# Edge counts in pieces of up to eight chunks, and node degrees as a row that is folded and turned

## The diff under test

Counting: a unit is cut into pieces of up to eight chunks. VectorE waits once for the slots of a whole piece, makes its pairs of one-hots, and signals once; TensorE waits once a piece and signals once.

Degrees: a group's four matmuls of a one-hot with two columns of ones become one matmul with a column of ones as the weights and the group's 500 one-hot columns as the moving operand, which leaves a row of 4 x 125 partial degrees. In a dense tile one such matmul covers four blocks of counts. VectorE folds the row to 125 numbers, TensorE turns it into a column with a matmul of one row in the next position, and the maximum and the reciprocal move to the row chain.

```diff
+    PIECE = COUNT_HOT // 2
...
-        deg_sum = bank[7][0:T, 0:2]
+        deg_row = bank[7][0:1, 0:GC * T]
+        deg_col = bank[5][0:T, C:C + 1]
...  TensorE, count
-                for c in range(unit.at, unit.at + unit.chunks):
-                    lo, key = hot_slot(c)
-                    pe.wait_ge(s_hot, c + 1)
-                    m = pe.matmul(out, lo, key, start=(c == WINDOW_AT[unit.window]), stop=(c + 1 == WINDOW_AT[unit.window + 1]))
-                    m.then_inc(s_counts if c + 1 == WINDOW_AT[unit.window + 1] else s_hot_free, 1)
+                for piece in PIECES_OF[unit.number]:
+                    pe.wait_ge(s_hot, piece.number + 1)
+                    for c in range(piece.at, piece.at + piece.chunks):
+                        lo, key = hot_slot(c)
+                        m = pe.matmul(out, lo, key, start=(c == WINDOW_AT[unit.window]), stop=(c + 1 == WINDOW_AT[unit.window + 1]))
+                    m.then_inc(s_counts if piece.closes else s_hot_free, 1)
...  TensorE, visit
-                    d = pe.matmul(deg_sum, onehot_s, ones16[:], start=False, stop=False, skip_group_check=True)
+                d = pe.matmul(deg_row, ones16[:, 0:1], part(hot_bytes, HOT, SLOT_HOT, hot, 0, SLOT_HOT).bitcast(F16),
+                              start=False, stop=False, skip_group_check=True)
...  TensorE, position
+            def turn_degrees(n):
+                pe.wait_ge(s_deg, n)
+                pe.matmul(deg_col, row_deg[0:1, 0:T], ones[0:1, 0:1], start=True, stop=True).then_inc(s_degc, 1)
...
-                    pe.wait_ge(s_deg, n)
+                    turn_degrees(n)
...
-                            pe.matmul(deg_sum, counts16[:, b, :], ones16[0:T, :], start=False, stop=False, skip_group_check=True)
+                            if b % GC == GC - 1 or b == NT - 1:
+                                first = b // GC * GC
+                                pe.matmul(deg_row[:, 0:(b + 1 - first) * T].rearrange("p (a t) -> p a t", t=T), ones16[0:T, 0:1],
+                                          counts16[:, first:b + 1, :], start=False, stop=False, skip_group_check=True)
...  VectorE, count
-                for u in range(unit.chunks):
-                    c, at = unit.at + u, unit.number % STAGED
-                    lo, key = hot_slot(c)
-                    if c >= COUNT_HOT:
-                        free(c - COUNT_HOT)
-                    dve.tensor_scalar(lo, iota[:, 0:T], lo_staged[:, at, u:u + 1], None, ALU.is_equal)
-                    dve.tensor_scalar(key, iota[:, 0:KEYS], key_staged[:, at, u:u + 1], None, ALU.is_equal).then_inc(s_hot, 1)
+                for piece in PIECES_OF[unit.number]:
+                    if piece.at + piece.chunks > COUNT_HOT:
+                        free(piece.at + piece.chunks - 1 - COUNT_HOT)
+                    for c in range(piece.at, piece.at + piece.chunks):
+                        at, u = unit.number % STAGED, c - unit.at
+                        lo, key = hot_slot(c)
+                        dve.tensor_scalar(lo, iota[:, 0:T], lo_staged[:, at, u:u + 1], None, ALU.is_equal)
+                        last = dve.tensor_scalar(key, iota[:, 0:KEYS], key_staged[:, at, u:u + 1], None, ALU.is_equal)
+                    last.then_inc(s_hot, 1)
...  VectorE, row_chain
-                st.after(STEPS_B - 1)
+                dve.wait_ge(s_degc, n + 1)
+                a = st.mark(dve.tensor_scalar(col["deg"][:], deg_col, 1.0, None, ALU.max))
+                st.after(a)
+                a = st.mark(dve.reciprocal(col["rdeg"][:], col["deg"][:]))
+                st.after(a)
...  VectorE, end of a position
-                dve.tensor_scalar(col["deg"][:], deg_sum[:, 0:1], 1.0, None, ALU.max).then_inc(s_deg, 1)
+                dve.tensor_reduce(row_deg[:], deg_row.rearrange("p (a t) -> p t a", t=T), AX_X, ALU.add).then_inc(s_deg, 1)
                 c = st.mark(dve.tensor_copy(junk, total[:, 0:C]))
-                dve.wait_ge(s_deg, one)
-                b = st.mark(dve.reciprocal(col["rdeg"][:], col["deg"][:]))
```

More of the change, by code:

```diff
@@ L127, in build @@
             UNITS.append(Unit(len(UNITS), w, offset, held, WINDOW_AT[w] + offset, offset == 0, offset + held == chunks))
+    Piece = namedtuple("Piece", "number at chunks closes")
+    PIECES = []
+    for unit in UNITS:
+        for offset in range(0, unit.chunks, PIECE):
+            held = min(PIECE, unit.chunks - offset)
+            PIECES.append(Piece(len(PIECES), unit.at + offset, held, unit.last and offset + held == unit.chunks))
+    PIECES_OF = [[piece for piece in PIECES if unit.at <= piece.at < unit.at + unit.chunks] for unit in UNITS]
     Spot = namedtuple("Spot", "dense tile units since")
@@ L366, in build @@
             "rstd", "deg", "rdeg", "w", "cnt", "pos", "sgn", "goal", "bit", "thr", "need")}
+        row_deg = sb("row_deg", [1, T])
         best = sb("best", [T, 1], I32)
@@ L424, in build @@
         s_rowout = [sem("s_rowout0"), sem("s_rowout1")]
-        s_lag = sem("s_lag")
+        s_lag, s_degc = sem("s_lag"), sem("s_degc")
         s_hot, s_hot_free, s_counts, s_evac = (sem(n) for n in ("s_hot", "s_hot_free", "s_counts", "s_evac"))
@@ L440, in build @@
         STEPS_A = (BODY // 2) * 2 * 2 * (TOPK // 8) + 2
-        STEPS_B = 3
+        STEPS_B = 2
         STEPS_C = 7 * 3
@@ L818, in stage @@
                 if unit.number >= STAGED:
-                    act.wait_ge(s_hot, UNITS[unit.number - STAGED].at + UNITS[unit.number - STAGED].chunks)
+                    act.wait_ge(s_hot, PIECES_OF[unit.number - STAGED][-1].number + 1)
                 at = windows[unit.window] + unit.offset
@@ L1093, in position @@
                     pe.wait_ge(s_aggfree, n)
-                    pe.wait_ge(s_deg, n)
+                    turn_degrees(n)
                 pe.matmul(total[:, 0:2], zeros16[:, 0:T], zeros16[:, 0:2], start=True, stop=False, skip_group_check=True)
-                pe.matmul(deg_sum, zeros16[:, 0:T], zeros16[:, 0:2], start=True, stop=False, skip_group_check=True)
+                pe.matmul(deg_row[:, 0:2], zeros16[:, 0:1], zeros16[:, 0:2], start=True, stop=False, skip_group_check=True)
                 if not at_.dense:
@@ L1108, in position @@
                 pe.matmul(total[:, 0:2], zeros16[:, 0:T], zeros16[:, 0:2], start=False, stop=True, skip_group_check=True)
-                pe.matmul(deg_sum, zeros16[:, 0:T], zeros16[:, 0:2], start=False, stop=True,
+                pe.matmul(deg_row[:, 0:2], zeros16[:, 0:1], zeros16[:, 0:2], start=False, stop=True,
                           skip_group_check=True).then_inc(s_agg, 1)
@@ L1114, in _ @@
             positions(position)
+            turn_degrees(NT)
             pe.wait_ge(s_cnt, 1)
@@ L1455, in count @@
                 dve.wait_ge(s_staged, unit.number + 1)
-                for u in range(unit.chunks):
-                    c, at = unit.at + u, unit.number % STAGED
-                    lo, key = hot_slot(c)
-                    if c >= COUNT_HOT:
-                        free(c - COUNT_HOT)
-                    dve.tensor_scalar(lo, iota[:, 0:T], lo_staged[:, at, u:u + 1], None, ALU.is_equal)
-                    dve.tensor_scalar(key, iota[:, 0:KEYS], key_staged[:, at, u:u + 1], None, ALU.is_equal).then_inc(s_hot, 1)
+                for piece in PIECES_OF[unit.number]:
[7 more added lines that the diff above has]
+                    last.then_inc(s_hot, 1)
             def free(c):
-                closed = sum(c >= end - 1 for end in WINDOW_AT[1:])
-                if c + 1 in WINDOW_AT:
+                held = next(piece for piece in PIECES if piece.at <= c < piece.at + piece.chunks)
+                closed = sum(piece.closes for piece in PIECES[:held.number + 1])
+                if held.closes:
                     dve.wait_ge(s_counts, closed)
                 else:
-                    dve.wait_ge(s_hot_free, c + 1 - closed)
+                    dve.wait_ge(s_hot_free, held.number + 1 - closed)
             tile_bytes, dst_bytes = tile_start[:].bitcast(U8), dstT[:].bitcast(U8)
@@ L1515, in row_chain @@
                 st.after(a)
-                st.mark(dve.tensor_scalar(w_all[:, tile:tile + 1], col["w"][:], br[:, 0:1], None, ALU.add))
+                dve.tensor_scalar(w_all[:, tile:tile + 1], col["w"][:], br[:, 0:1], None, ALU.add)
                 a = st.mark(dve.tensor_scalar(rowbuf[:, u, 2 * C:2 * C + 1], col["w"][:], br[:, 0:1], None, ALU.add))
@@ L1559, in position @@
                                          in1=junk, op0=ALU.mult, op1=ALU.add).then_inc(s_aggfree, 1)
-                assert st.n == STEPS_B and b == STEPS_B - 1
+                assert st.n == STEPS_B
             positions(position)
```

## What the kernel has to compute

```python
h_sparse = _maxk(feat @ W_neigh, 32)          # 32 largest of each row kept
msg = h_sparse[src]
summed = segment_sum(msg, dst, num_segments=n)
deg = segment_sum(ones(E), dst, num_segments=n)
neigh = summed / maximum(deg, 1.0)[:, None]
```

## Baseline

| what | value |
|---|---|
| median of 3 runs | 2388.86 us (2379.31 to 2396.28) |
| profiled execution | 2372.13 us, span 2370.0 us |
| TensorE busy | 1493.9 us (63%) |
| VectorE busy | 1303.8 us (55%) |
| GpSimd busy | 1114.2 us (47%) |
| ScalarE busy | 287.9 us (12%) |
| mean granted TensorE clock | 0.776 of full speed |

### Profiler output for the unedited kernel

The page is one execution under the profiler, slowest core; times in us unless marked ns, Lnnn a source line. Parts: engine busy times, 40 slices in busy tenths (PEclk is TensorE's granted clock), DMA queues, the critical chain, the costliest instruction groups (busy, mean ns, idle before and its releaser), DMA issues.

```text
span 2370.0 us, 29676 instructions
## 1 busy us (share of the span) xinstructions
PE 1493.9 (63%) x6995; PEld 943.7 (40%) x6995; DVE 1303.8 (55%) x4748; ACT 287.9 (12%) x764; POOL 1114.2 (47%) x1260
## 2 busy tenths in 40 slices
PE   2996543664644757764565575755657568743998
PEld 0553431342322524432343342533434344532666
DVE  5999723664744457464555466465655557564111
ACT  1453200000000001000000010101110101100211
POOL 2455646564756354455435535353454454433312
PEclk9998765777767777876687787877777678875999
DMA  9222333353433222223323323322232232331201
GB/s 173 63 78 61 109 94 94 91 137 93 119 87 96 77 81 80 78 82 89 87 61 92 92 69 90 89 83 82 73 94 78 83 95 77 91 90 51 68 18 29
DMA packets 128613, 199.87 MB, mean 84 GB/s; under 512 B 37597, under 2 KB 89644, under 8 KB 128511
## 3 DMA queue, kind: packets, MB, share of 16 engines
q0 software_dynamic: 53616, 131.54, 19.4%
q10 hardware_dynamic: 45176, 47.09, 7.3%
q1 hardware_dynamic: 29718, 20.03, 3.8%
HBM read 162.33 MB, written 35.71 MB: 84 GB/s over the span
## 4 chain that ended last, share of the span: by engine, by line
PE 27%; another core or an unknown queue 25%; DVE 24%; issue 15%; DVEq 3%; ACTq 2%; ACT 2%; SPq 1%; DMA 1%; POOL 0%; POOLq 0%
DVE region_k L1462 6%; PE bank L1104 6%; DVE region_k L1461 5%; PE bank L1044 4%; PE bank L1151 4%; PE bank L1165 3%; PE bank L1057 2%; PE bank L958 1%; DVEq L1445 1%; DVE region_r L1346 1%; ACTq L464 1%; DVE region_r L1342 1%; ACT region_k L874 1%; PE bank L1030 1%
## 5 line engine op out<-in xcount | busy, mean ns | idle before, releaser
L719 POOL DMA_INDIRECT ring<-rows_d,stage x928 | 927.3, 999 | 916.0 <-PE bank L1057 604.0
L1044 PE MATMUL bank<-region_k 128*125 128x500 f16 x978 | 399.8, 507 | 508.7 <-DVE region_k L1462 184.0
L1461 DVE TENSOR_SCALAR region_k<-iota,region_k 128x125 f16<-128x125 f16 x978 | 286.4, 293 | 457.0 <-remote 348.1
L1044 PEld LDWEIGHTS bank<-region_k 128*125 128x125 f16 x978 | 156.2, 167 | 738.1 <-issue 264.5
L1462 DVE TENSOR_SCALAR region_k<-iota,region_k 128x500 f16<-128x500 f16 x978 | 355.6, 364 | 19.5 <-issue 19.1
L1057 PE MATMUL bank<-ring,region_v 128*125 x1084 | 321.1, 421 | 47.2 <-issue 40.1
L1445 DVE SCALAR_TENSOR_TENSOR region_v<-iota,tile_start,dstT 128x500 f16 x271 | 198.3, 740 | 71.1 <-issue 34.4
L1057 PEld LDWEIGHTS bank<-ring,region_v 128*125 x1084 | 152.1, 140 | 134.3 <-issue 57.1
L874 ACT ACTIVATE region_k<-bank 125x500 f16<-125x500 f32 (+1 forms) x117 | 65.3, 577 | 1143.2 <-remote 875.8
L1058 PE MATMUL bank<-ones,region_v 128*125 128x2 f16 x1084 | 182.9, 169 | 25.5 <-issue 25.3
L1058 PEld LDWEIGHTS bank<-ones,region_v 128*125 x1084 | 154.1, 142 | 32.6 <-issue 32.4
(11 more groups left out here) (307 smaller groups left out, 1986.4 us busy)
## 6 DMA issues: line engine op xcount, KB each, us to landing
ring<-rows_d,stage POOLq DMA_INDIRECT x928
kept_d<-region_v ACTq DMA_DIRECT2D x50, 252.0 KB
region_v<-xT_d ACTq DMA_DIRECT2D x53, 125.0 KB
xT_d<-region_r ACTq DMA_DIRECT2D x51, 125.0 KB, 2.0
rows_d<-region_r SPq DMA_DIRECT2D x50, 125.0 KB
region_k<-in_x_dram ACTq DMA_DIRECT2D x50, 125.0 KB
out_dram<-region_v ACTq DMA_DIRECT2D x50, 125.0 KB
region_v<-in_x_dram SPq DMA_DIRECT2D x5, 1120.0 KB
```

Source lines behind the costliest of these rows:

```text
L719: pool.indirect_dma_start(out=ring[:, c, :], out_offset=None, in_=rows_d, in_offset=bass.IndirectOffsetOnAxis(ap=stage[:, c:c + 1], axis=0 ...
L1044: m = pe.matmul(out, lo, key, start=(c == WINDOW_AT[unit.window]), stop=(c + 1 == WINDOW_AT[unit.window + 1]))
L1461: dve.tensor_scalar(lo, iota[:, 0:T], lo_staged[:, at, u:u + 1], None, ALU.is_equal)
```

## A guess before measuring

The prediction took VectorE's counting chain, stretched by idle time, as the bound from 334 to 2112 us. 105 us gained and 60 lost left about 45 us net: 2345 us, range 2255 to 2425 us.

## Measured

Change in run time: +2.4%.

The changed kernel took 2442.25 us (median of 10 runs, 2425.69 to 2466.10) against 2385.11 us for the kernel before (10 runs). The ratio is 1.0242 with a 95% interval from 1.0198 to 1.0286: slower by 2.4%, where 2345 us was forecast with a range that ended at 2425 us. The profiled execution took 2454.16 us, its span 2452.1 us.

The account below looks back on a forecast made before the run.

Parts of the forecast that it names:

- an instruction stream that arrives late: VectorE's counting: 348.1 us of idle time ahead of the first comparison was taken for instructions arriving late under the gathers.
- 105 us were booked as a gain: Counting: about 85 us from removing roughly 860 waits from VectorE's program, perhaps another 20 from TensorE's shorter handshakes.
- put the gathers aside as no limit: GpSimd's gathers were said not to be the limit, since they wait 604.0 us for TensorE to free slots.
- the strongest way to the other side: Stops come from gathers whatever the program's length; only costs stay, about 2450 us; slower by over 1% had chance 0.23.
- the 60 us of costs: Losses in the sum: some 30 us for degrees on VectorE's chain, another 30 us for handing over pieces.
- The handover, booked at 30 us: TensorE ends up to 3 us after VectorE, half hidden; units of 9 to 13 chunks don't fit twice: 30 us.
- The degrees, booked at 30 us on the chain: VectorE: a 0.7 us fold replaces 155 ns, maximum and reciprocal join the row chain: +0.75 us a position, some 30 us.
- The degree matmuls, booked as even: TensorE: one matmul of 500 columns replaces four of two inside a 0.27 us pitch, nearly cancelling.

## Looking back

### Why the prediction was wrong

**The main cause.** While GpSimd's gathers run, the signals from TensorE to VectorE are late, and the time that counting takes depends on how many chunks VectorE may make before it needs one. Pieces of up to eight lower that number, from a median of 16 chunks before the first stop in a position to 12 with the pieces alone. With the pieces and the old degrees the kernel took 2465.08 us beside 2382.39 us, and the old kernel, chunk by chunk but with 12 slots in place of 16, took 2450.95 us beside 2384.41 us: by the ratio the loss of room to run ahead gives some 65 us without a piece, against some 99 us of the pieces. In the traces the time from the first comparison of a position to its last grew alike, by 83.4 us with 12 slots and by 97.1 us with pieces (from 864.1 us in sum). The intervals of the two ratios (1.0122 to 1.0419 and 1.0255 to 1.0582) overlap, so the two costs can't be told apart; whether the handing over of eight at once has a share of its own isn't settled. With the gathers left out, pieces cost only 22 us (1743.5 us beside 1721.54 us), so the rest needs the gathers. The traces point to the late signals as what it needs of them: TensorE's signals for counting came at least 9.2 us after their matmuls on average, and 0.01 us without the gathers.

**Where 16 slots become 12.** A piece can be begun only when all its slots are free, and a slot comes free only with the whole piece that holds it. Units of 9 chunks go as 8 and 1, and the next 8 need a slot of the first 8: VectorE stops after 9. Units of 6 stop after 12, units of 7 after 14. Single chunks can use all 16. The chunks that weren't made before the stop are made after it, at 0.42 us each on VectorE, and TensorE's next visits, which free the ring for the next gathers, come later. This last step is argued from the program; what the traces show of it is that the gathers' wait for TensorE grew from 604.0 to 706.6 us in the changed kernel.

**The step that failed: "an instruction stream that arrives late".** The 348.1 us of stops without a known releaser were put down to instructions, and 105 us were booked as a gain since some 860 waits would leave VectorE's program. Both halves are wrong. A wait rides on the comparison that it guards and is no instruction of its own here: of the 978 first comparisons 963 carry a wait in the kernel before and 158 with the pieces alone, and VectorE has 4748 instructions in either profile. And in the 40 us around the 12.74 us stop the instruction queue moved one packet, while the gathers' queue was the busy one; its transfers stop at 1037 us, and the burst of late signals came at 1039.03. DMA of the kernel before from 1010 to 1050 us, first in 40 slices, then by queue:

```profile
GB/s 127 33 102 131 82 53 127 127 61 74 131 131 78 82 102 131 127 78 90 107 131 131 94 70 98 131 131 0 0 0 0 0 0 0 0 0 0 0 66 89
...
q0 software_dynamic: 1009, 2.75, 23.3%
...
q8 instruction: 1, 0.02, 0.2%
```

The stops do come from the gathers whatever the length of the program. The prediction had put the gathers aside as no limit, since they wait 604.0 us for TensorE; with them left out, the idle time ahead of the first comparisons fell from 457.0 to 10.4 us and the kernel took 1721.54 us. That the stops might be the gathers' was named as the strongest way to the other side, with about 2450 us, and the time came out at 2442.25 us. That it came so near is in part luck: the 60 us of costs in it are the measured 57.1 us, but the two parts cost some 99 and 37 us when measured alone.

**The handover, booked at 30 us.** The prediction saw the last piece late on TensorE and the units of 9 to 13 that don't fit twice. Without gathers pieces cost 22 us, so the size was near; but it was priced at signals that arrive at once. With the gathers, whose signals come many microseconds late, the same pieces cost some 99 us. This is the term that was mis-sized.

**The degrees, booked at 30 us on the chain.** The fold was estimated at 0.7 us and took 665 ns; with the new degrees alone, the counts handed over chunk by chunk, the kernel took 2407.34 us beside 2382.39 us, by the ratio some 37 us (1.0155, 1.0043 to 1.0268). That was right in size, but not in its way. The new signal for the turned column makes the row chain wait: VectorE is idle for 121.5 us ahead of the maximum, 105.0 us of it in the 12 positions that count nothing. Other waits shrink there, and these positions take 20.6 us longer in sum (288.5 to 309.1). In the 37 positions after the first that count, the first comparison comes later by 30.1 us in sum, the steps from the fold on take 43.8 us longer (38.1 to 81.9), and the time from first to last comparison falls by 65.5 us (864.1 to 798.6); in all they take 14.7 us longer. Counting that begins later is nearer to the end of the gathers, but by 30.1 us it can win no more than that; why the rest of the 65.5 us went stays open.

**Why the whole costs less than its parts.** Pieces alone and degrees alone add up to some 136 us; together they cost 57.1 us. The traces show the same give-back in the pair: with the pieces in place the new degrees shorten the span of the counting by 67.1 us (961.2 to 894.1), while its first comparisons come later by 22.9 us in sum. How much of the difference is this and how much the runs' scatter isn't settled.

**The degree matmuls, booked as even.** One matmul of 500 columns replaces four of two. Their busy time fell, 182.9 to 104.3 us in the visits; no run had this part alone, so whether it gained any time isn't shown.

### What to carry to other kernels

A handover in larger pieces saves signals, and it also lowers how far the producer may run ahead of the consumer; count both in the unit that is worked on, for each size of remainder that the data brings, and price them at the latency that signals have in that stretch. An idle time "remote" whose consumer had finished long before may be a late signal: look at when the semaphore changed and at what other traffic ended just then. One run without that traffic tells a wait of the work from a wait of the signal.

### What the runs showed of the hardware

Signals between engines were not at once. With the gathers, the recorded changes of semaphores that could be put beside TensorE's counting matmuls (914 of 978, put in order and as close as they fit) came on average 9.2 us after the matmul's end, one in ten over 23 us, the latest 33.1 us; without the gathers they came 0.01 us after it. VectorE's signals to TensorE were less late: 0.7 us on average and 7.3 us at most, in the same way of counting. As far as the records go, TensorE's signals came in the order of their matmuls: that of the row sums came 18 us late, and those of the 16 finished counting matmuls after it. VectorE's waits for its own signals were hardly touched in the same stretch: the row chain's steps from 1005.83 us on took 5.1 us while gathers were issued, and 4.9 us in the median of all positions.

Fewer signals didn't cure it: with 159 for counting in place of 978, in the changed kernel, they were still 7.2 us late on average. The Trainium skill, in "VectorE: DVE Perf Modes" (in the section on the TRN2 errata), advises spacing dense completion signals from several engines because a high rate of them from one engine can deadlock another. No run here shows that; giving fewer of them gained no time. "Perfetto Trace Analysis" in the Trainium skill (section "Sequencer-only Instruction (DRAIN, etc)") calls the spread of a semaphore's update a "hidden tail" that the window of an instruction of the sequencer doesn't show. The traces here show such a tail behind TensorE's matmuls, as large as 33.1 us.

What of a gather delays the signals (the descriptors that GpSimd writes, the bytes, or the transfers' own signals) wasn't tried and stays open. Without the gathers the granted TensorE clock was also higher, 0.95 of full speed from 334 to 1460 us against 0.75 in the positions before, so not all of the 663 us that leaving them out saved is signals.
